# Tiles of 125 partitions that transfers fill or empty become 128 partitions high

## The chip, the cores and the metric

The kernel runs on one core of a Trainium2 chip. The metric is the device time of one execution in microseconds (us). The engines are TensorE (PE in the profile, its weight loads PEld), VectorE (DVE), ScalarE (ACT), GpSimd (POOL) and SyncE, whose queue (SPq) issues nearly all of the transfers. The transfers themselves are run by 16 DMA engines.

## What is computed

A graph layer over 1250 nodes with 1024 features and 20000 edges, sorted by destination, in float32:

```
xn  = layernorm(x)
x   = x + relu(agg(xn, edges) @ W + b) + mix(xn)      # graph convolution and 16-head linear attention
x   = x + ffn(layernorm(x))                            # gate/up/down with ternary weights, int8 activations
```

`agg` weights each edge by its normalised edge weight and by the degrees of its ends and sums over the edges of each destination. `mix` is attention with random Fourier features (256 of each of cosine and sine per head), without a softmax, and with an output projection `wo`. In the feed-forward part the three weight matrices are scaled by their mean magnitude and rounded to -1, 0 or 1.

## The kernel before

The 1250 rows are 10 tiles (NT) of 125 rows (TR), since 1250 = 10 x 125. Everything that is laid out by node or by edge row has 125 partitions; what is laid out by feature (transposed tiles, weights) has 128 (P). Four stages follow one another. Each is a block of its own: its SyncE program ends with waits for all of its stores, and only then does any engine begin the next stage.

- **Node stage** (`node_stage`). Ahead of its loop: SyncE loads the edge lists (`n_edget`), the first two x tiles (`n_xin`) and, through two buffers, the eight slices of W. VectorE takes the statistics of the first x tile (L300), ScalarE normalises it (L246), and behind it in ScalarE's order come the high parts of the eight W slices (L253); GpSimd subtracts to get the low parts of the first four (L214) and VectorE those of the last four (L380). A slice's low part frees its buffer for a next load. Meanwhile VectorE prepares edge tables step by step (L312 to L356). In the loop, for each tile: transposes, the product with W (L435), five windows of 25 destinations each of which builds a dense block of the adjacency matrix from one-hot matrices (L367, L370, L454). Stores: `xt_scr` (L165, 128 partitions), five of `at_scr` (L174) and `y_scr` (L178); load of the x tile after the next (L170).
- **Attention stage**. It reads `xt_scr`, writes `o_scr`, and all of its transfers have 128 partitions or are whole rows of feature layout. The diff doesn't touch it.
- **Output stage** (`output_stage`). Ahead of its loop: eight slices of `wo` through four buffers (L1174), split by ScalarE (L1218) and VectorE (L1244); GpSimd makes index tables (L1205 to L1212). In the loop, for each tile: 48 matmuls (L1333) of the attention's output `o_of` with `wo`, one-hot matrices of edge ends by VectorE (L1274 to L1281), 32 small matmuls on them for degrees and weight sums (L1340), the addition of x (L1290). SyncE's order in each tile is: load of a later `o_of` (L1187, 128 partitions, 500-byte pieces), load of a tile of `y_scr` into `y_sb` (L1189), load of a later x tile (L1192), store of the sum to the scratch tensor for the feed-forward stage (L1193). VectorE's order is: low part of the next `o_of` (L1262), the one-hot matrices of this tile, then L1290.
- **Feed-forward stage** (`feed_forward_stage`). It starts with loads in this order on SyncE: the first adjacency tile `f_araw` (L1468), `w_gate` (L1472), the second adjacency tile, the bias broadcast over the partitions (L1474), an x tile (L1465), `w_up` (L1476), an x tile. ScalarE's order is: high parts of y tiles 0 to 2 (L1525), high part of the first adjacency tile (L1521), y tiles 3 to 9, high part of the second adjacency tile, the sums of magnitudes of `w_gate` and `w_up` (L1530), the rounding of `w_gate` (L1534), then the square root for the first layernorm (L1571). TensorE's first sums (L1731) need the low part of the first adjacency tile (L1597). After two peeled steps comes a loop in which TensorE works without a break on L1748, L1767, L1775, L1781 and L1791. Results are stored from `o` (L1493), a part of the tile `f_raw1`.

The reading side of a stage's first tile looks like this:

```
sp.dma_start(xin[s][:, :], x[s * TR:(s + 1) * TR, :]).then_inc(s_x[s], 16)        # L151: 125 rows of 4096 bytes
sp.dma_start(at_scr[bass.ds(w, 1), :, :].rearrange("a p n -> p (a n)"),
             at[(s * WPT + q) % 2][:, :, :].rearrange("p j d -> p (j d)")
             ).then_inc(s_as[(s * WPT + q) % 2], 16)                               # L174: 125 rows of 1000 bytes
```

## Time and profile before

| | |
|---|---|
| runs | 1711.15 us median of 3 (1710.19 to 1711.88) |
| profiled execution | 1713.92 us, span from first to last instruction 1712.1 us |
| TensorE busy / weight loads | 1450.3 us (85%) / 1184.0 us (69%) |
| VectorE / ScalarE / GpSimd busy | 993.9 us (58%) / 742.4 us (43%) / 143.3 us (8%) |
| DMA | 106.16 MB in 48898 packets, mean 62 GB/s |
| mean granted TensorE clock | 0.931 of full speed |
| stages, by their first instructions | node 0, attention 351.6, output 1245.4, feed-forward 1423.6 us |

Busy shares are means over stages with different limits. TensorE is busy at 8 to 9 tenths inside the loops of all four stages and hardly at all at the seams between them; the seams are where one reads which wait ends last.

### The profile page before, as it was taken

To read this page: it belongs to the slowest core of one execution; us is meant where nothing else is said; L and a number is where in the kernel's file an instruction comes from. 1 tells how busy PE (TensorE), PEld (TensorE's weight loads), DVE (VectorE), ACT (ScalarE), POOL (GpSimd) and SP (SyncE) were. 2 spreads that over 40 slices of the span, in tenths; PEclk is the share of its full clock that TensorE was granted. 3 is DMA by queue.
4 is the path that set the end of the run, shared out by engine and by line. 5 is a ranking of instruction groups with operands and counts; after the bars stand their busy time and mean duration, and the time that the engine had idled before them with its cause. 6 is when DMAs were issued, how large, how long until landed. Compare 5 with 4: busy or idle time off the path is not lost. (4 is left out here: it accounts for less than half of the span.)

```text
span 1712.1 us, 29461 instructions
## 1 busy us (share of the span) xinstructions
PE 1450.3 (85%) x9818; PEld 1184.0 (69%) x9819; DVE 993.9 (58%) x1988; ACT 742.4 (43%) x1161; POOL 143.3 (8%) x248
## 2 busy tenths in 40 slices
PE   1887887849999999999999999999939983679994
PEld 1676776637796878869788796877828763556662
DVE  5776766734738466473754737557356563655553
ACT  2323232233646555555564645646420003545453
POOL 3343433400000000000000000000010000000000
PEclk9899899968999999999999999999969996899997
DMA  4212222160001000000000000000064445412221
GB/s 130 79 59 83 66 63 84 59 207 5 25 1 39 12 27 25 27 25 0 27 25 27 25 0 27 25 27 25 4 200 148 145 138 162 138 44 77 77 77 48
DMA packets 48898, 106.16 MB, mean 62 GB/s; under 512 B 15137, under 2 KB 29387, under 8 KB 48484
## 3 DMA queue, kind: packets, MB, share of 16 engines
q1 hardware_dynamic: 48868, 105.79, 19.5%
q8 instruction: 16, 0.26, 0.1%
q14 instruction: 14, 0.11, 0.0%
HBM read 73.93 MB, written 31.85 MB: 62 GB/s over the span
## 5 line engine op out<-in xcount | busy, mean ns | idle before, releaser
L1003 PE MATMUL a_psg<-a_x,a_wt 128*128 128x500 f32 (+1 forms) x1872 | 400.2, 365 | 14.5 <-DVE a_x L868 12.4
L1003 PEld LDWEIGHTS a_psg<-a_x,a_wt 128*128 128x128 f32 x1872 | 322.2, 195 | 73.7 <-issue 17.7
L879 DVE SCALAR_TENSOR_TENSOR a_r<-a_u,a_psf 125x512 f32<-125x512 f32 (+2 forms) x176 | 110.6, 628 | 183.0 <-ACT a_u L765 182.8
L367 DVE TENSOR_SCALAR n_ohs<-n_iotas,n_edget 125x1256 bf16<-125x1256 int16 x236 | 129.5, 549 | 66.6 <-issue 51.4
L765 ACT ACTIVATE a_u<-a_psf,a_cround 125x512 f32<-125x512 f32 (+2 forms) x176 | 112.8, 645 | 121.0 <-PE a_psf L1071 104.3
L1085 PEld LDWEIGHTS a_psa<-a_kv,a_qf 128*125 128x125 f32 x1280 | 145.3, 189 | 1.9
L1085 PE MATMUL a_psa<-a_kv,a_qf 128*125 128x65 f32 x1280 | 145.1, 271 | 0.0
L454 PE MATMUL n_psa<-n_ohd,n_ohs 125*128 125x75 bf16 x2320 | 107.8, 208 | 36.5 <-DVE n_ohd L370 32.5
L454 PEld LDWEIGHTS n_psa<-n_ohd,n_ohs 125*128 125x128 bf16 x2320 | 95.4, 104 | 43.8 <-DVE n_ohd L370 42.0
L274 ACT ACTIVATE n_sums<-n_psa 125x375 f32<-125x375 f32 x100 | 43.0, 482 | 179.0 <-PE n_psa L460 169.4
L1333 PE MATMUL o_pso<-o_wt,o_oh 128*125 128x512 f32 x480 | 117.0, 404 | 3.9 <-DVE o_oh L1262 3.9
L771 ACT ACTIVATE a_qf<-a_u,a_cquarter 125x512 f32<-125x512 f32 (+2 forms) x176 | 118.0, 670 | 0.0
L770 ACT ACTIVATE a_qf<-a_r 125x512 f32<-125x512 f32 (+2 forms) x176 | 102.8, 584 | 25.1 <-PE a_psa L1058 20.6
L1333 PEld LDWEIGHTS o_pso<-o_wt,o_oh 128*125 128x125 f32 x480 | 90.5, 190 | 26.2 <-issue 4.0
L435 PE MATMUL n_psy<-n_whi,n_xt 128*125 128x512 f32 x320 | 88.7, 416 | 14.1 <-DVE n_xt L389 14.1
L913 DVE TENSOR_TENSOR a_kl<-a_qf,a_kh 125x1024 fp32r<-125x1024 f32 x80 | 98.0, 1225 | 2.8
L1058 PE MATMUL a_psa<-a_kh,a_vh 125*65 125x512 f32 x160 | 65.5, 409 | 28.3 <-DVE a_kl L913 28.2
L370 DVE SCALAR_TENSOR_TENSOR n_ohd<-n_nodes,n_edget,n_wpart 125x75 bf16<-125x75 f32 x236 | 83.7, 355 | 5.0 <-POOL n_nodes L222 5.0
L435 PEld LDWEIGHTS n_psy<-n_whi,n_xt 128*125 128x125 f32 x320 | 59.1, 192 | 28.3 <-DVE n_xt L389 15.0
L1204 POOL MEMSET o_zero<- 1x125 bf16 x1 | 0.2, 194 | 892.2 <-POOLq L499 892.2
L882 DVE TENSOR_SCALAR a_u<-a_r 125x512 int32<-125x512 int32 (+2 forms) x176 | 70.5, 400 | 6.1
L1041 PE MATMUL a_psf<-a_bd,a_kt 128*125 128x512 f32 x240 | 68.8, 400 | 1.3 <-issue 1.2
(266 smaller groups left out, 2265.7 us busy)
## 6 DMA issues: line engine op xcount, KB each, us to landing
f_araw<-at_scr SPq DMA_DIRECT2D x12, 610.4 KB
at_scr<-n_at SPq DMA_DIRECT2D x50, 122.1 KB
n_xin<-in_x_dram SPq DMA_DIRECT2D x12, 500.0 KB
o_of<-o_scr SPq DMA_DIRECT2D x12, 500.0 KB, 15.1
o_x<-in_x_dram SPq DMA_DIRECT2D x12, 500.0 KB
f_xin<-x_scr SPq DMA_DIRECT2D x12, 500.0 KB
a_wraw<-in_wk_dram SPq DMA_DIRECT2D x10, 512.0 KB, 3.6
a_wraw<-in_wv_dram SPq DMA_DIRECT2D x10, 512.0 KB, 3.6
```

Of the source, the lines that this page charges most:

```text
L367: nc.vector.tensor_scalar(oh_s[par][:, h, :], iota_s[:, :], edge_t[:, 0, bass.ds(c, 1)], None, ALU.is_equal)
L370: nc.vector.scalar_tensor_tensor(out=oh_d[par][:, h, :].rearrange("p (m d) -> p m d", m=PARTS), in0=nodes[par][:, :, :], scalar=edge_t[:, ...
L435: ins = nc.tensor.matmul(ps_y[b][:, :], xt[s][:, part, k, :], w[:, k, b * 512:(b + 1) * 512], start=(m == 0 and k == 0), stop=(m == 2 and ...
L454: ins = nc.tensor.matmul(ps_a[par][j // 5][:, (j % 5) * PARTS * WIN:(j % 5 + 1) * PARTS * WIN], oh_s[par][:, h, j * TR:j * TR + P], oh_d[p ...
L765: nc.scalar.activation(ub[n % 2][0:rows, 0:size], fea[UNIT[n] % 3][0:rows, 0:size], ACT.Identity, bias=c_round[0:rows, 0:1]).then_inc(s_u, 1)
L770: nc.scalar.activation(sin_out, rb[n % 2][0:rows, 0:size], ACT.Sin, scale=-TWO_PI)
L771: nc.scalar.activation(cos_out, ub[n % 2][0:rows, 0:size], ACT.Sin, bias=c_quarter[0:rows, 0:1], scale=-TWO_PI).then_inc(s_sc, 1)
L879: nc.vector.scalar_tensor_tensor(out=r, in0=u, scalar=ROUND, in1=fea[UNIT[n] % 3][0:rows, 0:size], op0=ALU.subtract, op1=ALU.subtract).the ...
L913: nc.vector.tensor_tensor(kl[k][:, :, :], kf[k], kh[k][:, :, :].bitcast(F32), ALU.subtract).then_inc(s_kl, 1)
L1003: ins = nc.tensor.matmul(bank[:, 0:size], wt[:, m, pw, k, :], xa[:, px, k, o:o + size], start=(n == 0), stop=(n == MM - 1))
L1085: ins = nc.tensor.matmul(acc[h][0:TR, i * DV:(i + 1) * DV], qf[:, h, f, i * TR:(i + 1) * TR], kv[:, h, f, :], start=(f == 0), stop=(f == N ...
L1333: ins = nc.tensor.matmul(ps_o[2 * s + b], oh[s][:, po, k, :], wt[:, pw, k, b * 512:(b + 1) * 512], start=(a == 0 and k == 0), stop=(a == 2 ...
```

## The change

Every tile with 125 partitions that a transfer fills or empties gets 128 partitions, and the compute engines work on its first 125 through a view, as before. The scratch tensors and the inputs x and edges are padded to 128 rows per tile ahead of the launch, so that the other end of each transfer has 128 rows too. Where such a tile is stored without having been loaded (`n_y`, `n_at`, `o_xo`), GpSimd clears it once, with six memsets in all, so that the padding rows are defined. The store of the result (L1493) keeps its 125 rows, and so do all arithmetic, loops and the order of each queue.

```diff
--- node_stage
-        xin = [sb(f"n_xin{s}", [TR, D], F32) for s in range(2)]
+
+        xin_p = [sb(f"n_xin{s}", [P, D], F32) for s in range(2)]
+        xin = [a[0:TR, :] for a in xin_p]
...
-        ysb = [sb(f"n_y{s}", [TR, D], F32) for s in range(2)]
+        ysb_p = [sb(f"n_y{s}", [P, D], F32) for s in range(2)]
+        ysb = [a[0:TR, :] for a in ysb_p]
...
-        edge_t = sb("n_edget", [TR, 3, NCP], F32)
+        edge_p = sb("n_edget", [P, 3, NCP], F32)
+        edge_t = edge_p[0:TR, :, :]
...
-        at = [sb(f"n_at{s}", [TR, NT, WIN], F32) for s in range(2)]
+        at_p = [sb(f"n_at{s}", [P, NT, WIN], F32) for s in range(2)]
+        at = [a[0:TR, :, :] for a in at_p]
...
-            sp.dma_start(edge_t[:, :, 0:NC], edges).then_inc(s_edge, 16)
+            sp.dma_start(edge_p[:, :, 0:NC], edges).then_inc(s_edge, 16)
             for s in range(2):
-                sp.dma_start(xin[s][:, :], x[s * TR:(s + 1) * TR, :]).then_inc(s_x[s], 16)
+                sp.dma_start(xin_p[s][:, :], x[s]).then_inc(s_x[s], 16)
...
-                    sp.dma_start(xin[s][:, :], x[bass.ds(nxt * TR, TR), :]).then_inc(s_x[s], 16)
+                    sp.dma_start(xin_p[s][:, :], x[bass.ds(nxt, 1), :, :].rearrange("a p n -> p (a n)")
+                                 ).then_inc(s_x[s], 16)
...
-                                     at[(s * WPT + q) % 2][:, :, :].rearrange("p j d -> p (j d)")
+                                     at_p[(s * WPT + q) % 2][:, :, :].rearrange("p j d -> p (j d)")
...
-                                 ysb[s][:, :]).then_inc(s_ys[s], 16)
+                                 ysb_p[s][:, :]).then_inc(s_ys[s], 16)
...
@@ gpsimd
+            for s in range(2):
+                nc.gpsimd.memset(ysb_p[s][:, :], 0.0).then_inc(s_pad, 1)
+                nc.gpsimd.memset(at_p[s][:, :, :], 0.0).then_inc(s_pad, 1)
+            pool.wait_ge(s_pad, 4)
...
@@ scalar, ahead of the loop
+            act.wait_ge(s_pad, 4)
--- output_stage
-        xin = [sb(f"o_x{s}", [TR, D], F32) for s in range(2)]
-        xout = [sb(f"o_xo{s}", [TR, D], F32) for s in range(2)]
-        edge_t = sb("o_edge", [TR, 3, NC], F32)
+        xin_p = [sb(f"o_x{s}", [P, D], F32) for s in range(2)]
+        xin = [a[0:TR, :] for a in xin_p]
+        xout_p = [sb(f"o_xo{s}", [P, D], F32) for s in range(2)]
+        xout = [a[0:TR, :] for a in xout_p]
+        edge_p = sb("o_edge", [P, 3, NC], F32)
+        edge_t = edge_p[0:TR, :, :]
...
-                                 xout[s][:, :]).then_inc(s_st[s], 16)
+                                 xout_p[s][:, :]).then_inc(s_st[s], 16)
...
@@ gpsimd
             nc.gpsimd.memset(wpart[:, :, 0], 1.0).then_inc(s_cst, 1)
-            pool.wait_ge(s_cst, 4)
+            for s in range(2):
+                nc.gpsimd.memset(xout_p[s][:, :], 0.0).then_inc(s_cst, 1)
+            pool.wait_ge(s_cst, 6)
             nc.gpsimd.tensor_copy(iota_t[:, :, :], iota_t[:, :, :].bitcast(I32)).then_inc(s_cst, 1)
             nc.gpsimd.tensor_copy(iota_p[:, :, :], iota_p[:, :, :].bitcast(I32)).then_inc(s_cst, 1)
...
@@ vector
-            dve.wait_ge(s_cst, 6)
+            dve.wait_ge(s_cst, 8)
--- feed_forward_stage
-        bias = sb("f_bias", [TR, D], F32)
-        a_raw = [sb(f"f_araw{s}", [TR, WPT, NT, WIN], F32) for s in range(2)]
+        bias_p = sb("f_bias", [P, D], F32)
+        bias = bias_p[0:TR, :]
+        a_raw_p = [sb(f"f_araw{s}", [P, WPT, NT, WIN], F32) for s in range(2)]
+        a_raw = [a[0:TR, :, :, :] for a in a_raw_p]
...
-        xin = [sb(f"f_xin{s}", [TR, D], F32) for s in range(2)]
+        xin_p = [sb(f"f_xin{s}", [P, D], F32) for s in range(2)]
+        xin = [a[0:TR, :] for a in xin_p]
...
--- laid_out
+    def padded(a, axis):
+        return np.pad(a, [(0, P - TR if i == axis else 0) for i in range(a.ndim)])
+
     by_chunk = [a.astype(np.float32).reshape(NC, TR) for a in (src, dst, edge_weight)]
-    return {"x": x, "edges": np.stack([a.T for a in by_chunk], axis=1), "dst_rows": by_chunk[1], "gnn_w": L0_gnn_W,
+    return {"x": padded(x.reshape(NT, TR, D), 1), "edges": padded(np.stack([a.T for a in by_chunk], axis=1), 0), "dst_rows": by_chunk[1], "gnn_w": L0_gnn_W,
...
--- graph_layer
-    y_scr = scratch("y_scr", (NT, TR, D))
+    y_scr = scratch("y_scr", (NT, P, D))
...
-    at_scr = scratch("at_scr", (NW, TR, NT * WIN))
+    at_scr = scratch("at_scr", (NW, P, NT * WIN))
...
-    x1_scr = scratch("x1_scr", (NT, TR, D))
+    x1_scr = scratch("x1_scr", (NT, P, D))
...
-    with nc.sbuf_tensor("y_sb", [TR, NT, D], F32R) as y_sb, nc.sbuf_tensor("norm_sb", [TR, NT, 2], F32) as norm:
+    with nc.sbuf_tensor("y_sb", [P, NT, D], F32R) as y_sb, nc.sbuf_tensor("norm_sb", [TR, NT, 2], F32) as norm:
...
-        feed_forward_stage(nc, y_sb, at_scr, norm, x1_scr, gnn_b, w_gate, w_up, w_down, out)
+        feed_forward_stage(nc, y_sb[0:TR, :, :], at_scr, norm, x1_scr, gnn_b, w_gate, w_up, w_down, out)
```

## Rows read from the trace of the kernel before

**Rows 1.** Busy time by stretch: each engine, granted clock, DMA share, GB/s.

```profile
344.00:349.00 5.00, 0.00 (x0) 0.00 (x0) 0.00 (x0) 0.00 (x0) 0.00 (x0) 0.52 0.32 98
1408.00:1421.00 13.00, 0.00 (x0) 0.00 (x0) 2.06 (x11) 0.22 (x1) 0.00 (x0) 0.55 0.30 121
1245.00:1256.00 11.00, 0.00 (x0) 0.00 (x0) 4.75 (x4) 4.23 (x4) 4.80 (x6) 0.52 0.77 252
1340.00:1400.00 60.00, 57.52 (x335) 46.40 (x334) 36.49 (x38) 5.67 (x6) 0.00 (x0) 0.97 0.46 144
1424.00:1434.00 10.00, 0.00 (x0) 0.00 (x0) 3.67 (x3) 2.79 (x3) 0.33 (x2) 0.50 0.88 215
```

**Rows 2.** Transfers of 128 partitions: count, KB each, median us from issue to landing.

```profile
a_wraw<-in_wk_dram SPq DMA_DIRECT2D x10, 512.0 KB, 3.6
...
xt_scr<-n_xraw SPq DMA_DIRECT2D x10, 500.0 KB, 8.8
...
o_scr<-a_ot SPq DMA_DIRECT2D x8, 625.0 KB, 3.9
...
f_raw<-in_w_gate_dram SPq DMA_DIRECT2D x1, 2048.0 KB, 15.1
f_raw<-in_w_up_dram SPq DMA_DIRECT2D x1, 2048.0 KB, 20.7
```

**Rows 3.** Waits of SyncE's queue: who for whom, us, times, longest.

```profile
SPq L1198 <- DMA x_scr<-o_xo: 14.5, 1, 14.5
...
SPq L185 <- DMA y_scr<-n_y: 5.1, 1, 5.1
```

**Rows 4.** Start of the node stage in order of time: start, us, instruction, idle before.

```profile
11.79 0.69 DVE L300 BATCH_NORM_STATS2 n_bn<-n_xin 125x6 f32<-125x512 f32 x1 [11.65 <-DMA n_xin<-in_x_dram]
...
18.02 0.31 DVE L324 CAST n_wpart<-n_wrest 125x164 bf16<-125x164 f32 x1
18.37 2.29 DVE L325 TENSOR_TENSOR n_wrest<-n_wrest,n_wpart 125x164 f32<-125x164 f32 x1
...
18.06 4.79 POOL L214 TENSOR_TENSOR n_wlo<-n_wraw,n_whi 128x1024 fp32r<-128x1024 f32 x2 [14.05 <-ACT n_whi L253]
```

**Rows 5.** End of the node stage and start of the attention stage, in order of time.

```profile
343.56 0.26 SPq L178 DMA_DIRECT2D y_scr<-n_y  x1
...
351.75 0.52 POOL L694 MEMSET a_qf<- 128x512 f32 x1
```

**Rows 6.** Start of the output stage in order of time, GpSimd and VectorE.

```profile
1248.37 1.85 POOL L1212 CAST o_iotap<-o_iotap 125x2000 f32<-125x2000 int32 x1
...
1251.17 4.97 DVE L1244 TENSOR_TENSOR o_wt<-o_wraw,o_wt 128x1024 fp32r<-128x1024 f32 x4 [8.46 <-ACT o_wt L1218]
```

**Rows 7.** Loop of the output stage in order of time.

```profile
1283.84 11.37 PE L1333 MATMUL o_pso<-o_wt,o_oh 128*125 128x512 f32 x48
...
1322.99 11.38 PE L1333 MATMUL o_pso<-o_wt,o_oh 128*125 128x512 f32 x48
...
1392.98 11.36 PE L1333 MATMUL o_pso<-o_wt,o_oh 128*125 128x512 f32 x48
...
1405.65 2.04 PE L1340 MATMUL o_psh<-o_rhs,o_ohp 125*125 125x40 bf16 x32 [1.31 <-DVE o_rhs L1281]
...
1407.33 0.93 SPq L1193 DMA_DIRECT2D x_scr<-o_xo  x1
```

**Rows 8.** Start of the feed-forward stage in order of time.

```profile
1423.55 0.28 SPq L1468 DMA_DIRECT2D f_araw<-at_scr  x1
...
1434.33 1.27 ACT L1521 ACTIVATE f_ah<-f_araw 125x1250 fp32r<-125x1250 f32 x1 [7.54 <-DMA f_araw<-at_scr]
...
1460.59 3.62 ACT L1530 ACTIVATE f_wut<-f_raw 128x4096 bf16<-128x4096 f32 x1 [10.12 <-DMA f_raw<-in_w_up_dram]
...
1463.62 0.21 DVE L1682 BATCH_NORM_AGGREGATE f_mv<-f_bn 125x2 f32<-125x12 f32 x1
...
1467.80 0.28 ACT L1571 ACTIVATE f_std<-f_mv,f_eps 125x1 f32<-125x1 f32 x1
```

More of the change, by code:

```diff
@@ L113, in node_stage @@
         s_ident = sem("n_const")
+        s_pad = sem("n_cleared")
         s_split = sem("n_w_high")
@@ L1175, in _ @@
                 if k == KD - 1:
-                    sp.dma_start(edge_t[:, :, :], edges).then_inc(s_e, 16)
+                    sp.dma_start(edge_p[:, :, :], edges).then_inc(s_e, 16)
                     for s in range(2):
@@ L1179, in _ @@
                                      ).then_inc(s_o[s], 16)
-                        sp.dma_start(xin[s][:, :], x[s * TR:(s + 1) * TR, :]).then_inc(s_x[s], 16)
+                        sp.dma_start(xin_p[s][:, :], x[s]).then_inc(s_x[s], 16)
             for s in range(2):
@@ L1191, in _ @@
                     sp.wait_ge(s_add, (i * 2 + s) * 2 + 6)
-                    sp.dma_start(xin[s][:, :], x[bass.ds(nxt * TR, TR), :]).then_inc(s_x[s], 16)
+                    sp.dma_start(xin_p[s][:, :], x[bass.ds(nxt, 1), :, :].rearrange("a p n -> p (a n)")
+                                 ).then_inc(s_x[s], 16)
                     sp.dma_start(x1_scr[bass.ds(i * 2 + s, 1), :, :].rearrange("a p n -> p (a n)"),
-                                 xout[s][:, :]).then_inc(s_st[s], 16)
+                                 xout_p[s][:, :]).then_inc(s_st[s], 16)
             sp.wait_ge(s_hp, HIST_STEPS)
@@ L1460, in load_a @@
             def load_a(s, t):
-                sp.dma_start(a_raw[s][:, :, :, :].rearrange("p w j d -> p w (j d)"),
+                sp.dma_start(a_raw_p[s][:, :, :, :].rearrange("p w j d -> p w (j d)"),
                              at_scr[bass.ds(t * WPT, WPT), :, :].rearrange("w p n -> p w n")).then_inc(s_a[s], 16)
             def load_x(s, t):
-                sp.dma_start(xin[s][:, :], x1_scr[bass.ds(t, 1), :, :].rearrange("a p n -> p (a n)")).then_inc(s_x[s], 16)
+                sp.dma_start(xin_p[s][:, :], x1_scr[bass.ds(t, 1), :, :].rearrange("a p n -> p (a n)")).then_inc(s_x[s], 16)
             def first_a(s):
-                sp.dma_start(a_raw[s][:, :, :, :].rearrange("p w j d -> p w (j d)"),
+                sp.dma_start(a_raw_p[s][:, :, :, :].rearrange("p w j d -> p w (j d)"),
                              at_scr[s * WPT:(s + 1) * WPT, :, :].rearrange("w p n -> p w n")).then_inc(s_a[s], 16)
@@ L1473, in _ @@
             first_a(1)
-            sp.dma_start(bias[:, :], gnn_b.rearrange("(a n) -> a n", a=1).broadcast_to([TR, D])).then_inc(s_nb, 16)
+            sp.dma_start(bias_p[:, :], gnn_b.rearrange("(a n) -> a n", a=1).broadcast_to([P, D])).then_inc(s_nb, 16)
             load_x(0, 0)
```

## The prediction

> **What bounds the kernel now.** I read the stretches first. TensorE is busy 57.52 of 60 us even in the slower half of the output loop [rows 1], so inside the loops there is little to win; the seams between the stages stand empty, and there I asked what the transfers do. Two stretches have only 125-row transfers left to finish: the end of the node stage and the end of the output stage. In them the mean DMA share is 0.32 and 0.30 [rows 1]. Of 16 engines that is 5.1 and 4.8: five engines work and eleven are idle, at 98 and 121 GB/s. Where 128-row transfers of weights run, the share is 0.77 at 252 GB/s [rows 1], which at a full share would be 327 GB/s. So a busy engine moves some 20 to 25 GB/s in either case, and the 125-row transfers are slow because only five engines carry them. A 128-row transfer uses the five as well, behind what is queued on them: a 128-row store takes 3.9 us in the attention stage, where no 125-row transfer runs, and 8.8 us in the node stage [rows 2].
>
> The Trainium skill says the same of the cause (DMA: Bandwidth & Descriptors, "Why a DMA increments its semaphore by 16 and not by 1"): the number of engines is the largest up to 16 that divides the slowest dimension of both ends, which makes 5 of 125 and 16 of 128. The two shares agree. If the rule did not hold here, the sum below would be near nothing; that case is the second rival.
>
> So the change should shorten each touched transfer's moving time to about 5/16. What that is worth is read where a transfer ends a wait, and these are four places.
>
> **1. Start of the node stage: 5.4 us.** VectorE stands for 11.65 us until the first x tile lands [rows 4], behind the edge lists on the same five engines. After the change 80 + 246 + 524 KB stand in the line up to it: 0.85 MB at 327 GB/s is 2.6 us. The issue is at about 2.3 us, and 2 us is what is left of a 512 KB load of 3.6 us [rows 2] when 1.6 us of moving is taken off. I take it as landed at 6.3 us. From there everything shifts by 5.4 us together: the normalising, behind it in ScalarE's order the W slices, GpSimd's subtractions from 18.06 [rows 4], whose loads through two buffers have the queue to themselves and keep their 3.5 us. Bounds: 3.6 us after the issue at best (5.9 us, gain 5.8), 8.8 us at worst (11.1 us, gain 0.6).
>
> The four memsets stand ahead of GpSimd's first subtraction. A 128x512 one takes 0.52 us [rows 5], so 128x1024 about 1.0 and 128x250 about 0.3, in all 2.6 us. GpSimd sat idle for 14.05 us before 18.06 [rows 4], so from 4.0; it is done at 6.6, and the first subtraction now wants to start at 12.6. They cost nothing with 6 us in hand, and 2.6 us if that cover were gone. ScalarE's new wait is ahead of its loop at about 37 us and never waits; behind it would be the whole loop.
>
> **2. End of the node stage: 3.3 us.** The last `y_scr` store is issued at 343.56 [rows 5]; SyncE waits for it last, for 5.1 us [rows 3], and the next stage's first memsets run from 351.6 [rows 5]. With 0.8 us for the change of stages, as between the landing at 1422.8 and 1423.55 below, it took 7.2 us. At 128 rows the nearest row is the 3.9 us of the 128-row store with nothing before it. Gain 3.3; 0 if it takes the 8.8 us of the other one. In the node loop no wait ends with a transfer, so its other transfers win nothing.
>
> **3. Output stage: 16.5 us.** Its loop starts tiles at 1283.84 and, three tiles later, at 1322.99 [rows 7]: 13.05 us each, TensorE without a break. From there the load of `o_of` comes ever later, VectorE's one-hot matrices stand behind it in its order, and the last tile starts at 1392.98. Eight tiles at 13.05 us would have put it at 1283.84 + 104.4 = 1388.2, which is 4.7 us; TensorE's idle 1.31 us for the last one-hot matrices [rows 7] goes with it, together 6.0. Each tile moves 2.06 MB, which at 144 GB/s (share 0.46) [rows 1] fills 14.3 us, more than the 13.05; at 327 GB/s it is 6.3 us, so TensorE becomes the bound again and the loads are covered.
>
> After the last addition SyncE waits 14.5 us for the store issued at 1407.33 [rows 3, 7], which lands at 1422.8. After the change it has only the x load before it: 1.05 MB at 327 GB/s is 3.2 us, plus the 2 us, so 5.0 in place of 15.5. The next stage then starts 10.5 us after the 6.0, in all 16.5. Bounds for that store: 3.9 and 8.8 us, so 12.7 to 17.6 for the stage. The degree arithmetic, which ends 3 us after TensorE, stays just below.
>
> Against this stand the two memsets of 1.0 us each ahead of GpSimd's two casts. The long cast moves from 1248.37 to about 1250.4 and ends at 1252.3, while VectorE's first subtraction of `wo` wants to start at 1251.17 [rows 6]. VectorE has been held by GpSimd before: L325 took 2.29 us beside L214, where L324 of the same width took 0.31 [rows 4]. So up to 1.1 us is lost on the line that leads to the first product. The last `wo` slice, though, no longer shares engines with the 125-row edge and x loads behind it, which may return 1 to 2 us. I put both at nothing, and carry 1.2 us either way.
>
> The Trainium skill has this hold as a lock on a port pair that VectorE and GpSimd share (SBUF — State Buffer, "SBUF: two separate sides"), the loser blocked for the whole instruction. By it the loss is the 1.1 us in full; by the row it is the same, and only the return is open.
>
> **4. Start of the feed-forward stage: 9.4 us.** Two waits follow one another. The first adjacency tile lands 10.8 us after its issue, and ScalarE's L1521 waits 7.54 us for it [rows 8]. With the 2 us of it fixed, 8.8 x 5/16 = 2.8 gives 4.8 us: gain 6.0, up to TensorE's first sums and from there to VectorE's L1682, which ended at 1463.83, 40.3 us into the stage, and would now at 34.3. But ScalarE was later still: `w_up` landed 37.0 us in, then three of its passes, and L1571 ran 44.25 us in, 7.2 us after the landing [rows 8]. Up to and with `w_up` 6.3 MB are issued. At 215 GB/s at a share of 0.88 [rows 1] the full rate is 244 GB/s: 25.8 us and 2 of latency make 27.8; at 327 GB/s it is 21.3. L1571 then runs at the later of 34.3 and landing + 7.2 (28.5 to 35.0). I take 34.8: gain 9.4. The next steps to the loop are a chain of ScalarE and VectorE work on ternary weights that shifts whole; `w_down` had some 4 us in hand. Bounds: 7 (first tile at 7.5 us) to 10.5.
>
> The loop after it is TensorE's alone, and the last store keeps 125 rows: nothing at either.
>
> **Sum.** 5.4 + 3.3 + 16.5 + 9.4 = 34.6 us. Against the profiled execution's own 1713.92 us (span 1712.1) that is 1679.3; it lay 2.8 us over the median of the runs, 1711.15, so for the runs 1676.5. Bounds of the four terms: 0.6 + 0 + 12.7 + 7 less 1.2 is 19 us (1692); 5.8 + 3.3 + 17.6 + 10.5 plus 1.2 is 38 (1673). A TensorE clock that falls in other stretches moves it by 2 or 3 us either way.
>
> **Rivals.**
> - *The weights hold the feed-forward start.* If the 2 MB transfers are bound by something other than the five engines, `w_up` still lands 37 us in, and term 4 is gone: 1686. For it: they are 128 rows high already, and took 15.1 and 20.7 us [rows 2]. Against: 20.7 is counted behind five 125-row and one 2 MB transfers. Chance 0.10.
> - *The height is not what picks the engines,* or the memory side is the limit. Then all four terms are gone: 1711, or some tenths more for 2.4% more bytes. Against it stand 0.32 and 0.30. Chance 0.03.
> - *Slower: VectorE is held by the memsets and casts.* Place: the output stage's first subtractions, 1.1 us, and the node stage's first statistics, up to 0.3. It decides only if the four gains come to less than 1.4 us; that needs the rival above as well, and gives 1713. A larger loss would have to come from all sixteen engines writing into SBUF beside the compute engines; but L1333 takes 11.36 to 11.38 us for 48 matmuls early and late in the output loop [rows 7], where the engines in use are full. Chance 0.02.
>
> **Chances and range.** Forecast 0.85, first rival 0.10, the others 0.05. A measurement of this kernel tells 0.2% (3.4 us) from no change. Faster 0.95, same 0.03, slower 0.02. The range, with the clock's wandering and the first rival at its edge, is 1669 to 1687.
>
> **What would show it.** Right: share near 0.3 gone at both ends of stages; VectorE's first statistics at 6 to 7 us; the seam waits of SyncE at 2 and 5 us instead of 5.1 and 14.5; output tiles at 13.05 us to the end; ScalarE's wait for `w_up` short or gone; L1571 about 35 us into its stage. Wrong: shares of 0.3 in the same stretches; a new wait for `w_up` above 4 us; tiles above 13.3 us; VectorE's L1244 starting at 1.1 us or more after ScalarE's L1218 beyond what is shifted. The forecast would fail most if a seam's store has a fixed part far above 2 us.

## The result, and the profile after

The changed kernel takes 1660.57 us (median of 4 runs, 1658.54 to 1662.29) against 1711.44 us for the kernel before (1710.19 to 1711.88, 4 runs), a ratio of 0.970 with a 95% interval of 0.969 to 0.972: 50.9 us faster. The prediction was 1676.5 us, 34.6 us faster, with a range down to 1669. The time lies outside it: the sign and four gains were right, and a fifth gain of some 15 us was ruled out in a sentence. The profiled execution of the kernel after took 1658.54 us (span 1656.8) and is the fastest of its runs, that of before lay over its median; so the two spans differ by 55.3 us, and the stage figures below add up to that; 4.4 us of it are the scatter of single executions.

The stages, each from its first instruction to that of the next one. The node loop runs from ScalarE's first pass over x of the loop to the last `y_scr` issue, the output part to the last `x_scr` issue.

| part | before | after | gain | predicted |
|---|---|---|---|---|
| node stage up to its loop | 42.82 | 37.48 | 5.3 | 5.4 |
| node loop | 300.74 | 285.24 | 15.5 | 0 |
| last `y_scr` store and change of stage | 8.01 | 3.13 | 4.9 | 3.3 |
| attention stage | 893.79 | 891.65 | 2.1 | 0 |
| output stage to its last store | 161.97 | 155.38 | 6.6 | 6.0 |
| that store and change of stage | 16.22 | 5.51 | 10.7 | 10.5 |
| feed-forward stage | 288.55 | 278.41 | 10.1 | 9.4 |

The same stretches of the kernel after as in [rows 1], in the columns given there: the end of the node stage, the end and the start of the output stage, its loop, and the start of the feed-forward stage.

```profile
326.50:331.00 4.50, 1.32 (x7) 1.36 (x8) 0.00 (x0) 0.14 (x1) 0.63 (x7) 0.50 0.91 313
1373.50:1377.50 4.00, 0.00 (x0) 0.00 (x0) 2.20 (x12) 0.22 (x1) 0.00 (x0) 0.61 0.82 254
1217.50:1229.00 11.50, 0.00 (x0) 0.00 (x0) 5.99 (x4) 4.72 (x5) 6.54 (x8) 0.50 0.70 249
1310.00:1365.00 55.00, 55.00 (x334) 45.29 (x333) 37.73 (x39) 5.43 (x5) 0.00 (x0) 1.00 0.53 170
1379.00:1390.00 11.00, 4.34 (x10) 3.45 (x11) 9.57 (x8) 9.84 (x10) 0.29 (x1) 0.50 0.97 352
```

The wait for the output stage's last store has a share of 0.82 in place of 0.30, and the start of the feed-forward stage, where 128-row weights had run behind 125-row tiles, 0.97 at 352 GB/s in place of 0.88 at 215. In the output loop TensorE is now busy for all of 55 us.

The transfers, as in [rows 2]. Not only those that the diff touches are shorter: `xt_scr`, `w_gate` and `w_up` were 128 rows high before, and they no longer share engines with 125-row ones.

```profile
o_of<-o_scr SPq DMA_DIRECT2D x12, 500.0 KB, 6.0
y_scr<-n_y SPq DMA_DIRECT2D x10, 512.0 KB, 2.7
x_scr<-o_xo SPq DMA_DIRECT2D x10, 512.0 KB, 5.0
xt_scr<-n_xraw SPq DMA_DIRECT2D x10, 500.0 KB, 3.2
f_raw<-in_w_gate_dram SPq DMA_DIRECT2D x1, 2048.0 KB, 8.9
f_raw<-in_w_up_dram SPq DMA_DIRECT2D x1, 2048.0 KB, 15.6
```

SyncE's waits for stores, against [rows 3]; the last one, for the 125-row store of results that was left alone, is as it was.

```profile
SPq L1520 <- DMA out_dram<-f_raw: 5.8, 1, 5.8
SPq L1214 <- DMA x_scr<-o_xo: 4.3, 1, 4.3
...
SPq L192 <- DMA y_scr<-n_y: 0.8, 1, 0.8
```

The start of the node stage, the last `y_scr` store and the first subtractions of the output stage, in order of time, against [rows 4 to 6].

```profile
5.10 0.94 POOL L218 MEMSET n_y<- 128x1024 f32 x1
5.99 0.30 POOL L219 MEMSET n_at<- 128x250 f32 x1
6.32 0.69 DVE L312 BATCH_NORM_STATS2 n_bn<-n_xin 125x6 f32<-125x512 f32 x1 [6.18 <-DMA n_xin<-in_x_dram]
...
12.35 2.36 POOL L225 TENSOR_TENSOR n_wlo<-n_wraw,n_whi 128x1024 fp32r<-128x1024 f32 x1 [6.05 <-ACT n_whi L264]
...
322.72 0.33 SPq L185 DMA_DIRECT2D y_scr<-n_y  x1
...
1222.26 1.86 POOL L1230 CAST o_iotap<-o_iotap 125x2000 f32<-125x2000 int32 x1
1222.60 5.99 DVE L1262 TENSOR_TENSOR o_wt<-o_wraw,o_wt 128x1024 fp32r<-128x1024 f32 x4 [7.58 <-ACT o_wt L1236]
```

The first x tile lands at 6.3 us; the memsets end at the same moment, and GpSimd still waits 6.05 us before its first subtraction. In the output stage the group of four subtractions takes 5.99 us against 4.97 in [rows 6]: the first is held by the cast.

The output loop against [rows 7]: tiles 13.05 us apart to the last one, and the last store.

```profile
1281.86 11.37 PE L1351 MATMUL o_pso<-o_wt,o_oh 128*125 128x512 f32 x48
...
1321.01 11.38 PE L1351 MATMUL o_pso<-o_wt,o_oh 128*125 128x512 f32 x48
...
1360.18 11.37 PE L1351 MATMUL o_pso<-o_wt,o_oh 128*125 128x512 f32 x48
...
1371.39 1.99 PE L1358 MATMUL o_psh<-o_rhs,o_ohp 125*125 125x40 bf16 x32
1372.88 0.38 SPq L1209 DMA_DIRECT2D x_scr<-o_xo  x1
```

The start of the feed-forward stage against [rows 8]. The adjacency tile is waited for 1.16 us instead of 7.54, `w_up` 0.95 us instead of 10.12, and what ScalarE's square root (L1592, L1571 before) now waits for is VectorE's statistics.

```profile
1378.39 0.39 SPq L1489 DMA_DIRECT2D f_araw<-at_scr  x1
...
1382.80 1.27 ACT L1542 ACTIVATE f_ah<-f_araw 125x1250 fp32r<-125x1250 f32 x1 [1.16 <-DMA f_araw<-at_scr]
...
1397.06 3.62 ACT L1551 ACTIVATE f_wut<-f_raw 128x4096 bf16<-128x4096 f32 x1 [0.95 <-DMA f_raw<-in_w_up_dram]
...
1412.22 0.29 ACT L1592 ACTIVATE f_std<-f_mv,f_eps 125x1 f32<-125x1 f32 x1 [0.75 <-DVE f_mv L1703]
```

**Where the fifth gain sits.** Most of it sits at one place in each tile of the node loop: VectorE ends the statistics of the next tile (L307) and starts the first one-hot matrix of the next window (L367). Before, first VectorE, then SyncE's queue around it:

```profile
73.04 0.16 DVE L307 SCALAR_TENSOR_TENSOR n_nmr<-n_mv,n_rstd 125x1 f32<-125x1 f32 x1
76.87 0.55 DVE L367 TENSOR_SCALAR n_ohs<-n_iotas,n_edget 125x1256 bf16<-125x1256 int16 x1 [3.68 <-issue]
```

```profile
69.42 0.26 SPq L178 DMA_DIRECT2D y_scr<-n_y  x1
70.43 0.35 SPq L165 DMA_DIRECT2D xt_scr<-n_xraw  x1
71.03 2.25 SPq L170 DMA_DIRECT2D n_xin<-in_x_dram  x1
```

After, at the same place of the same tile:

```profile
67.69 0.16 DVE L319 SCALAR_TENSOR_TENSOR n_nmr<-n_mv,n_rstd 125x1 f32<-125x1 f32 x1
69.65 0.55 DVE L379 TENSOR_SCALAR n_ohs<-n_iotas,n_edget 125x1256 bf16<-125x1256 int16 x1 [1.80 <-issue]
```

In the nine tiles that have a store of y ahead of this place the gap was 2.8 to 3.7 us (29.2 in sum) and is 1.4 to 1.8 us (13.6). In the first tile, which has none, it is 1.04 us in both. That is 15.6 us of VectorE's time. TensorE's gap behind it, ahead of its first product with the new one-hot matrix, goes from 31.1 to 17.9 us over the same tiles. The waits by engine say it too, VectorE and TensorE of before and then of after (who for whom, us, times, longest):

```profile
DVE n_ohs L367 <- issue: 51.4, 42, 3.7
PE n_psa L454 <- DVE n_ohd L370: 32.5, 15, 4.0
```

```profile
DVE n_ohs L379 <- issue: 29.5, 37, 1.8
PE n_psa L466 <- DVE n_ohd L382: 20.0, 17, 2.3
```

"Issue" is idle time for which the profile shows no releaser. What VectorE's instruction stream holds there is `window_range` in `build`: a `value_load` of one word of `table`, which lies in SBUF, into a register, and the arithmetic that unpacks it. It is no compute instruction and counts as neither busy nor waiting, but the trace has it by name, as a TENSOR_LOAD of VectorE's sequencer that reads `n_table`. In the tile shown, first before and then after (times in ns):

```profile
L139 DVEq TENSOR_LOAD <-n_table x1: 2623/2623/2623, 73.2 to 73.2; - x1
```

```profile
L145 DVEq TENSOR_LOAD <-n_table x1: 748/748/748, 67.8 to 67.8; - x1
```

In the first tile the load takes 0.34 us in both kernels. In the nine others it takes 1.7 to 2.6 us before (19.7 in sum) and 0.3 to 0.75 us after (4.1). The 15.6 us by which the gaps shrink are thus the load itself; the rest of the gap, with the arithmetic, is 1.06 and 1.05 us in each.

The loop's 15.5 us, as TensorE sees them, are not all of this kind. The whole node loop before and then after, in the columns of [rows 1]:

```profile
42.82:343.56 300.74, 253.69 (x3028) 203.38 (x3028) 208.44 (x535) 88.33 (x181) 122.42 (x200) 0.92 0.22 70
```

```profile
37.48:322.72 285.24, 250.23 (x3028) 200.43 (x3028) 210.19 (x535) 88.34 (x181) 121.75 (x200) 0.95 0.21 75
```

TensorE's waits for one-hot matrices are 12.5 us shorter (32.5 against 20.0). Another 3.5 us is busy time: the same 3028 matmuls take 253.69 us at a mean granted clock of 0.92 and 250.23 us at 0.95. In four other executions of the new loop, or of one with 126 rows, they take 250.4 to 251.6 us at 0.93 to 0.94. No run here separates that part from the waits, so why the clock was higher stays open.

### The profile page after: what moved, and what is told of

Read it like the earlier page. It is cut to its first block and busy times, and to the rows that moved or that the text cites. A ratio compares the mean times of both kernels' runs of the same rounds, so it can differ in the third digit from the quotient of the medians.

```text
span 1656.8 us, 29478 instructions
## 1 busy us (share of the span) xinstructions
PE 1444.6 (87%) x9818; PEld 1180.3 (71%) x9819; DVE 996.2 (60%) x1988; ACT 742.5 (45%) x1161; POOL 146.8 (9%) x254
## 5 line engine op out<-in xcount | busy, mean ns | idle before, releaser
L1015 PEld LDWEIGHTS a_psg<-a_x,a_wt 128*128 128x128 f32 x1872 | 322.6, 196 | 71.7 <-issue 15.6
L466 PEld LDWEIGHTS n_psa<-n_ohd,n_ohs 125*128 125x128 bf16 x2320 | 93.8, 103 | 32.5 <-DVE n_ohd L382 31.0
L447 PE MATMUL n_psy<-n_whi,n_xt 128*125 128x512 f32 x320 | 87.1, 410 | 14.4 <-DVE n_xt L401 14.4
```

Source lines behind the costliest of these rows:

```text
L447: ins = nc.tensor.matmul(ps_y[b][:, :], xt[s][:, part, k, :], w[:, k, b * 512:(b + 1) * 512], start=(m == 0 and k == 0), stop=(m == 2 and ...
L466: ins = nc.tensor.matmul(ps_a[par][j // 5][:, (j % 5) * PARTS * WIN:(j % 5 + 1) * PARTS * WIN], oh_s[par][:, h, j * TR:j * TR + P], oh_d[p ...
L1015: ins = nc.tensor.matmul(bank[:, 0:size], wt[:, m, pw, k, :], xa[:, px, k, o:o + size], start=(n == 0), stop=(n == MM - 1))
```

## The experiments

All ran beside the kernel before, whose median in the three sets of runs was 1713.78, 1714.18 and 1712.62 us. Where two variants are compared by stage, the table's stretches are used. Stretches that a variant does not touch show the scatter of single executions: over the kernel after and the experiments with 128-row (or nearly so) loops the node loop of unchanged code lies between 285.2 and 286.6 us, the output loop between 155.4 and 156.4, and the attention stage between 890.0 and 895.3.

### 1. The register load ahead of the tile's work

If the gap is the register load, it is cured by a load that is under way before the tile's subtractions and statistics, whatever the height of the transfers. One edit, made once in the kernel before and once in the kernel after:

```
-            def build(par, w):
+            def build(par, w, ahead=None):
...
-                first, visits, before = window_range(dve, w)
+                first, visits, before = ahead or window_range(dve, w)
...
                     t = i * 2 + s
+                    ahead = window_range(dve, dve.snap(t * WPT + 1))
...
-                        build((s * WPT + q + 1) % 2, dve.snap(t * WPT + q + 1))
+                        build((s * WPT + q + 1) % 2, dve.snap(t * WPT + q + 1), ahead if q == 0 else None)
```

In the kernel before:

> The kernel before, with VectorE's register load of the window word for the first window of each tile moved ahead of the tile's own work in the node loop; nothing else. Theory A (the unforecast 15.5 us of the node loop are VectorE's register load out of SBUF, which lasts longer while transfers are under way, and which only in this place has no queued work to hide it): the idle time ahead of the first one-hot matrix of a tile falls from 3.0 to 3.7 us to about 0.5 to 1 us, and the kernel is 15 to 22 us faster than before (1689 to 1696). Theory B (what is late there is the fetching of code behind a branch): the gap stays at 3 us and the time within 3 us of before.

In the kernel after:

> The changed kernel with the same move of the register load. Theory A: the gap of 1.4 to 1.8 us falls to about 0.5 us or less and the kernel is 8 to 12 us faster than the changed one (1649 to 1653 against 1660.6). Theory B: no change, 1658 to 1663.

The first took 1692.07 us (1691.07 to 1694.8), ratio 0.988 (0.986 to 0.990); the second 1650.67 us (1648.58 to 1653.48), ratio 0.963 (0.961 to 0.964), 9.9 us below the kernel after. VectorE at the place of the gap, first in the edited kernel before, then in the edited kernel after:

```profile
73.16 0.16 DVE L307 SCALAR_TENSOR_TENSOR n_nmr<-n_mv,n_rstd 125x1 f32<-125x1 f32 x1
73.94 0.55 DVE L367 TENSOR_SCALAR n_ohs<-n_iotas,n_edget 125x1256 bf16<-125x1256 int16 x1 [0.63 <-issue]
```

```profile
68.02 0.16 DVE L319 SCALAR_TENSOR_TENSOR n_nmr<-n_mv,n_rstd 125x1 f32<-125x1 f32 x1
68.81 0.55 DVE L379 TENSOR_SCALAR n_ohs<-n_iotas,n_edget 125x1256 bf16<-125x1256 int16 x1 [0.63 <-issue]
```

The gap is 0.63 us in both (0.27 in the first tile), although in the first one the five-engine transfers run as before. That is what theory A says, and both times lie in its ranges. The node loop is 280.4 us there and 277.4 us in the second: with the load moved, the height of the transfers is worth 3.0 us in the loop, and 15.5 us without. The loads of the other windows stand where they stood, and ahead of their one-hot matrices there is still more "issue" with the 125-row transfers: 31.7 us of it in all, against 21.9. So the missed gain went for the most part through this load. TensorE's sequencer reads the same table for itself, and its load for the same window of each tile was stretched too: the ten take 16.9 us before and 6.6 after. In the edited kernel before they still take 17.1 us while the loop is 20.3 us shorter, so those loads were not what the loop waited for.

### 2. Which transfers stretch it

Each of the next four undoes the height for some of the transfers of the node loop. Where a store goes back to 125 rows, the padding rows of its scratch tensor are stored once ahead of the loop. All three kinds together:

```
+            sp.dma_start(y_scr[:, TR:P, :].rearrange("t p n -> p t n"),
+                         ysb_p[0][TR:P, :].unsqueeze(1).broadcast_to([P - TR, NT, D])).then_inc(s_rest, 16)
...
-                    sp.dma_start(xin_p[s][:, :], x[bass.ds(nxt, 1), :, :].rearrange("a p n -> p (a n)")
+                    sp.dma_start(xin_p[s][0:TR, :], x[bass.ds(nxt, 1), 0:TR, :].rearrange("a p n -> p (a n)")
...
-                        sp.dma_start(at_scr[bass.ds(w, 1), :, :].rearrange("a p n -> p (a n)"),
+                        sp.dma_start(at_scr[bass.ds(w, 1), 0:TR, :].rearrange("a p n -> p (a n)"),
...
-                    sp.dma_start(y_scr[bass.ds(i * 2 + s, 1), :, :].rearrange("a p n -> p (a n)"),
-                                 ysb_p[s][:, :]).then_inc(s_ys[s], 16)
+                    sp.dma_start(y_scr[bass.ds(i * 2 + s, 1), 0:TR, :].rearrange("a p n -> p (a n)"),
+                                 ysb_p[s][0:TR, :]).then_inc(s_ys[s], 16)
```

> The changed kernel with the three transfers inside the node loop (x load, at_scr store, y_scr store) back at 125 rows; all else stays 128 rows high, and the padding rows of the scratch tensors are stored once ahead of the loop. If the height of the loop's transfers is the cause of the 15.5 us: gap back at 3 to 3.7 us and 1674 to 1678, plus some 4 us for the seam at the stage's end: 1676 to 1682. If the gain of the loop comes from elsewhere (placement of the tiles in SBUF, clock phases): 1662 to 1667, the seam alone.

It took 1679.75 us (1677.08 to 1680.76), ratio 0.979 (0.977 to 0.981). The gap is back at 2.9 to 3.7 us in eight of nine tiles (1.7 in the other), the node loop at 301.25 us, the seam behind it at 7.94. (The padding stores themselves wait 12.0 us ahead of the loop, of which 2 us show.)

The store of y alone:

> The changed kernel with only the y_scr store of the node loop back at 125 rows (padding rows stored once ahead of the loop). Theory: VectorE's register load is slowed by 125-row transfers that are under way when it is issued, and the y_scr store is issued some 4 us ahead of it: gap 2.5 to 3 us, some 8 us slower in the loop, plus 4 us at the seam, which this store ends: 1670 to 1674. If it is the x load, issued 2 us ahead, that does it: gap 1.5 us and only the seam, 1664.

1675.27 us (1672.66 to 1676.87), ratio 0.977 (0.974 to 0.980). The node loop takes 295.28 us, 10.0 more than in the kernel after, the seam 6.61 instead of 3.13. The gap is 2.6 to 2.7 us in seven of nine tiles. In its transfers `xt_scr`, still 128 rows high and issued right behind the store of y, is back at 8.3 us. The time lies a little above the expected 1670 to 1674, the gap within what was expected:

```profile
66.98 0.16 DVE L324 SCALAR_TENSOR_TENSOR n_nmr<-n_mv,n_rstd 125x1 f32<-125x1 f32 x1
69.48 0.55 DVE L384 TENSOR_SCALAR n_ohs<-n_iotas,n_edget 125x1256 bf16<-125x1256 int16 x1 [2.34 <-issue]
```

The x loads of the loop alone:

> The changed kernel with only the x load of the node loop back at 125 rows. Theory: gap 2.5 to 3.5 us, 8 to 15 us slower than the changed kernel, 1668 to 1675. If the y_scr store does it: 1660 to 1662.

1662.85 us (1662.79 to 1663.01), ratio 0.970 (0.968 to 0.973); the loop 288.69 us, 3.4 more. The time is in neither of the two expected ranges, but the gap decides for the second: it is 1.4 to 2.0 us, hardly more than in the kernel after.

The `at_scr` stores alone:

> The changed kernel with only the five at_scr stores of each tile of the node loop back at 125 rows. They move a quarter as much each, one is issued 4 us ahead of the register load and done by then: gap 1.5 us, within 2 us of the changed kernel but for 1 us of the padding store ahead of the loop, 1660 to 1664. If any 125-row transfer does it: gap 3 us and 1675.

1664.90 us (1662.26 to 1666.75), ratio 0.971 (0.969 to 0.974), again just above what was expected; the loop 289.74 us, 4.5 more, with gaps between 1.4 and 2.3 us, where 1.5 was expected.

The variants side by side, all in us and each from one profiled execution: VectorE's first load in each of the nine tiles, summed; TensorE's waits for one-hot matrices; the busy time of its 3028 matmuls; the mean granted clock of the loop; the loop.

| node loop | nine loads | TensorE waits | TensorE busy | clock | loop |
|---|---|---|---|---|---|
| before | 19.7 | 32.5 | 253.7 | 0.92 | 300.7 |
| after | 4.1 | 20.0 | 250.2 | 0.95 | 285.2 |
| all three at 125 | 18.4 | 31.1 | 253.7 | 0.93 | 301.3 |
| `y_scr` at 125 | 13.3 | 28.5 | 251.6 | 0.93 | 295.3 |
| `at_scr` at 125 | 7.3 | 23.0 | 250.5 | 0.95 | 289.7 |
| x at 125 | 4.5 | 20.0 | 253.1 | 0.93 | 288.7 |

The store of y accounts for 9.2 of the 14.3 us of load time that come back with all three, and for 8.5 of the 11.1 us of TensorE's waits. It is issued 3.2 to 6.4 us ahead of the load in the kernel before, and `xt_scr`, issued right behind it, is still on its way when the load comes: it lands 3.5 to 7.5 us after the load's start. In the kernel after, `xt_scr` has landed by then, or lands within 0.6 us, in five of the nine tiles, and the load takes 0.31 to 0.32 us; in the other four it lands 0.9 to 1.3 us after the load's start, and the load takes 0.46 to 0.75 us. The `at_scr` stores add 3.2 us of load time. The x load adds 0.4 us and nothing to the waits: its 3.4 us in the loop are almost all busy time of TensorE at a lower clock, so they did not come through the register load. Unchanged loops scatter by 1.4 us in this measure, so 2 us of the 3.4 are above the scatter, and their cause stays open.

### 3. Is it the height of 128, or the number of engines?

All padded transfers at 126 rows, and at 127:

```
+HP = 126
...
-        xin_p = [sb(f"n_xin{s}", [P, D], F32) for s in range(2)]
+        xin_p = [sb(f"n_xin{s}", [HP, D], F32) for s in range(2)]
...
-    y_scr = scratch("y_scr", (NT, P, D))
+    y_scr = scratch("y_scr", (NT, HP, D))
...
```

> The changed kernel with all padded tiles and scratch tensors 126 partitions high in place of 128. If the number of engines is the largest divisor up to 16 (14 for 126): all gains stay, 1660 to 1666, with a DMA share near 0.88 where only these transfers run. If a full height of 128 is what matters: back to about 1711.

At 126 rows: 1664.53 us (1661.57 to 1667.17), ratio 0.970 (0.968 to 0.972), 4.0 us above the kernel after. Its profiled execution, the slowest of its four, is 8.6 us longer than that of the kernel after: 2.3 us of it lie in the attention stage, where scatter reaches that far, 2.7 in the feed-forward stage, and 1.2 in the seam behind the node loop. The gap is 1.4 to 1.9 us; `xt_scr` takes 4.2 us. While its last `y_scr` store moves alone, the share is 0.86, which is 13.8 of 16 engines:

```profile
324.50:326.00 1.50, 0.00 (x0) 0.00 (x0) 0.00 (x0) 0.00 (x0) 0.00 (x0) 0.70 0.86 276
```

> The kernel after, with all padded transfers at 127 rows instead of 128 (126 rows gave 1664.5 us). If the height sets the number of engines by its largest divisor, as 125 rows by five and 126 by fourteen, 127 rows, a prime, go by one engine: each such transfer takes some five times what it took at 125 rows, the DMA share in those stretches is near 0.06, and the kernel takes over 2 ms. If rows are merely spread over what engines there are with a small loss away from 128, it takes 1660 to 1670 us.

At 127 rows, one more than that: 3031.79 us (one run). SyncE's waits for the last stores, and the stretch in which it waited for the last `x_scr` store:

```profile
SPq L1215 <- DMA x_scr<-o_xo: 32.7, 1, 32.7
...
SPq L193 <- DMA y_scr<-n_y: 19.5, 1, 19.5
```

```profile
2341.00:2372.00 31.00, 0.00 (x0) 0.00 (x0) 0.00 (x0) 0.00 (x0) 0.00 (x0) 0.50 0.06 26
```

A share of 0.06 is one engine of 16, at 26 GB/s; at that rate the 508 KB of a `y_scr` store take some 20 us, as the 19.5 us waited. So 125, 126, 127 and 128 rows do not form a slope. What counts is the number of engines: five (0.30 and 0.32 in [rows 1]), some fourteen (0.86), one (0.06), and sixteen (0.96 from 323.5 to 324.5 us of the kernel after). The rule named in the prediction (the Trainium skill, DMA: Bandwidth & Descriptors, "Why a DMA increments its semaphore by 16 and not by 1") makes 14 of 126 and gives 127 partitions as an example of 1. The 0.06 and the 0.86 agree.

VectorE's register load in this kernel says something too:

```profile
L146 DVEq TENSOR_LOAD <-n_table x50: 300/306/592, 87.0 to 712.9; - x50
```

With one engine busy at the first load of every tile (share 0.07), that load takes 0.30 to 0.34 us, as short as any. Slow transfers as such do not stretch it.

### 4. The terms of the sum, one by one

The feed-forward stage's loads of adjacency, x1 and bias back at 125 rows:

```
-                             at_scr[bass.ds(t * WPT, WPT), :, :].rearrange("w p n -> p w n")).then_inc(s_a[s], 16)
+                             at_scr[bass.ds(t * WPT, WPT), 0:TR, :].rearrange("w p n -> p w n")).then_inc(s_a[s], 16)
...
-                sp.dma_start(xin_p[s][:, :], x1_scr[bass.ds(t, 1), :, :].rearrange("a p n -> p (a n)")).then_inc(s_x[s], 16)
+                sp.dma_start(xin_p[s][0:TR, :], x1_scr[bass.ds(t, 1), 0:TR, :].rearrange("a p n -> p (a n)")).then_inc(s_x[s], 16)
```

> The changed kernel with the loads of the feed-forward stage (adjacency tiles, x, bias) back at 125 rows. The prediction's fourth term, 9.4 us, should come back in full (the profile after shows 10.1): 1669 to 1672, w_up landing 37 us into the stage again. If the weights hold themselves: 1660 to 1663.

1669.15 us (1667.37 to 1671.36), ratio 0.974 (0.971 to 0.976), 8.6 us above the kernel after. ScalarE waits 6.87 us for the first adjacency tile and 9.8 us for `w_up`, which is 128 rows high in this kernel as in all others; `w_up` lands 36.8 us into the stage, as expected, and the square root comes 44.0 us into it, as the 44.25 of [rows 8], instead of 33.8. So the weights were late because of the 125-row tiles ahead of them.

The output stage's x, y, x1 and edge transfers back at 125 rows:

```
-                    sp.dma_start(y_sb[:, bass.ds(i * 2 + s, 1), :].rearrange("p a n -> p (a n)").bitcast(F32),
-                                 y_scr[bass.ds(i * 2 + s, 1), :, :].rearrange("a p n -> p (a n)")).then_inc(s_y, 16)
+                    sp.dma_start(y_sb[0:TR, bass.ds(i * 2 + s, 1), :].rearrange("p a n -> p (a n)").bitcast(F32),
+                                 y_scr[bass.ds(i * 2 + s, 1), 0:TR, :].rearrange("a p n -> p (a n)")).then_inc(s_y, 16)
...
-                                 xout_p[s][:, :]).then_inc(s_st[s], 16)
+                                 xout_p[s][0:TR, :]).then_inc(s_st[s], 16)
```

> The kernel after, with the output stage's loads of x, y and x1, the edge nodes' store and the x1 store back at 125 rows (the three padding rows of the x1 scratch are stored once, apart). If the output stage's gain is the earlier first tile and the shorter stores, as the prediction had it: the stage goes from 160.9 us back to 176 to 179, the wait for the x1 stores from 4.3 to about 14.5, and the kernel takes 1676 to 1679 us. If part of those 17.3 us comes from elsewhere (a tile's own work sped up), the stage comes back to 165 to 170 us only and the kernel to 1665 to 1670.

1678.00 us (1675.06 to 1680.11), ratio 0.979 (0.977 to 0.981), 17.4 us above the kernel after. Its last store and change of stage take 16.31 us, 10.8 more than after (16.22 before), and SyncE's wait is back. The kernel's time is in the first expected range; the stage takes 180.6 us, 1.6 more than the 179 expected at most:

```profile
SPq L1219 <- DMA x_scr<-o_xo: 14.0, 1, 14.0
```

The loop part takes 164.29 us, 8.9 more than after; 6.6 of that is what the change gave, 1.35 come ahead of the first product (24.85 us into the stage instead of 23.50), where this variant has its one padding store, a wait of 11.9 us. Its last tiles drift from 13.05 to 14.0, 14.5, 14.3 and 14.4 us, as the bytes of a tile demand.

### 5. The memsets that I had priced at nothing

```
             for s in range(2):
                 nc.gpsimd.memset(xout_p[s][:, :], 0.0).then_inc(s_cst, 1)
```

These lines moved behind GpSimd's two casts:

> The kernel after, with POOL's two memsets of the output stage's x tiles issued behind the casts of the output weights instead of ahead of them. If they hold VectorE's first subtraction of that stage (2.59 us instead of 1.24) and that lies on the path: the first of the four is 1.24 us again, and the stage and the kernel are 1.0 to 1.4 us faster (1659.2 to 1659.6 us). If the held subtraction is hidden by the wait for the first products, or the memsets only hold something else: within 0.3 us of the kernel after.

```profile
1226.28 2.42 DVE L1262 TENSOR_TENSOR o_wt<-o_wraw,o_wt 128x1024 fp32r<-128x1024 f32 x2 [7.53 <-ACT o_wt L1236]
```

The first two subtractions take 1.21 us each, though the two memsets now run beside them (from 1226.08 to 1227.92 us): the hold is gone. Nothing follows from it. The last of the eight starts 17.9 us into the stage (it is 17.9 in the kernel after too), because it waits for the loads through ScalarE; the first product comes 23.5 us in, in both. The kernel took 1658.67 us (1655.69 to 1663.04), ratio 0.967 (0.966 to 0.969), and its profiled stage 161.3 us against 160.9. The median is 1.9 us below that of the kernel after, outside both expected ranges, but inside the two spreads, and no stretch shows it. (The casts are those of the index tables, not of weights as the expectation calls them.)

### 6. All that the runs suggest, together

The early register load, the memsets behind the casts, and the store of results, the last with 125 rows, issued in two parts in every tile (the expectation speaks of the last tile alone):

```
+RA = 112
...
-                    sp.dma_start(out[bass.ds(b * TR, TR), :], o[s]).then_inc(s_st[s], 16)
+                    sp.dma_start(out[bass.ds(b * TR, RA), :], o[s][0:RA, :]).then_inc(s_st[s], 16)
+                    sp.dma_start(out[bass.ds(b * TR + RA, TR - RA), :], o[s][RA:TR, :]).then_inc(s_st[s], 16)
```

> The kernel after with three things together: the node loop's register load ahead of the tile's work, the memsets behind the casts, and the last tile's store of results issued as 112 rows and 13 rows. From the runs so far the first gives 1650.7 us; the second adds up to 1 us; the third should bring the wait at the end from 5.8 us to about 3, since both parts go by more engines than 125 rows do. Sum: 1646 to 1649 us. If the end's wait is not set by the number of engines, 1649 to 1651.

1647.07 us (1646.28 to 1648.9), ratio 0.961 (0.960 to 0.963): 13.5 us below the kernel after, and the fastest here. The wait at the end:

```profile
SPq L1523 <- DMA out_dram<-f_raw: 2.3, 1, 2.3
```

It was 5.8 us. Those 3.5 us are of the size of the 3.6 us between this kernel and the one with the early load alone (1650.67 us), though the two profiled feed-forward stages differ by 2.2 us only (276.6 and 278.7), and each kernel's runs spread over 2.6 us or more. Rows that can't be padded can be cut into parts that many engines carry.

## Why the prediction was wrong

**The mechanism: right.** Five of 16 engines by the shares of [rows 1], all 16 after; the runs at 126 and 127 rows (shares 0.86 and 0.06) show that it is the number and not the height.

**Start of the node stage: right.** 5.3 us of 5.4; x landed at 6.3, the memsets were done then, and GpSimd had 6.05 us in hand.

**End of the node stage: right in kind, under-sized.** 4.9 us instead of 3.3. I had taken 3.9 us for the store, from another one [rows 2]; it takes 2.7 us in the median of ten, and the whole seam 3.1. The run with the store of y back at 125 rows has it at 6.6.

**The step that failed:** "In the node loop no wait ends with a transfer, so its other transfers win nothing." It gained 15.5 us. The statement is true of waits on semaphores, and that is all I had looked for. An earlier step had already closed the question: "inside the loops there is little to win" was read from the output loop, where TensorE is busy 57.52 of 60 us, while in the node loop it is busy 253.7 of 300.7 us. In each of nine tiles VectorE stood some 3 us under the name "issue", in all 51.4 us for the one-hot matrices, the second largest entry of VectorE's waits, and TensorE waited for the result. Of that idle time 19.7 us were the loads of one word from SBUF into a register, which got longer while stores were on their way; after the change they are 4.1 us. The sign was in the trace of before: the same load took 0.34 us in the first tile, where no store of y was moving, and 1.7 to 2.6 in the nine others. Moving the load alone gave 20.3 us in the loop of the kernel before; with it moved, the height was worth 3.0. Of the 15.5 us, 12.5 are TensorE's shorter waits for these matrices and 3.5 its shorter busy time at a higher granted clock, for which the runs give no cause.

**The attention stage: nothing, as predicted.** The 2.1 us are not the change's: thirteen executions whose attention code is the same spread over 890.0 to 895.3 us.

**Output stage: right.** 17.3 us of 16.5, in its two parts 6.6 of 6.0 and 10.7 of 10.5; undoing the height there cost 17.4. The hold of VectorE happened as feared (1.35 us: a first subtraction of 2.59 us instead of 1.24). I had set it against a return from the loads. The run with the memsets moved shows that it is hidden altogether behind the wait for the last `wo` slices. The rule on the port pair (the Trainium skill, SBUF — State Buffer, "SBUF: two separate sides") agrees with the hold itself: the first subtraction starts at 1222.60, 0.34 us behind the cast that ends at 1224.1, and ends at 1225.2, 1.1 us behind it, where alone it takes 1.24 us in all. The run with the memsets moved shows no price of it on the path.

**Feed-forward start: right.** 10.1 us of 9.4. The adjacency chain ended 33.8 us into the stage (I had 34.3), and `w_up` landed 18.7 us in, earlier than both my values of 21.3 and 27.8: the share was 0.97, and the rate 352 GB/s, above the 327 that I had taken as full. So the weights had some room, the rival that lets them hold the start had no part, and the term hung on the first adjacency tile. Here the right size is in part luck: my 34.8 us came from a landing of `w_up` between two values that were both too late. (The loads up to `w_up` are 6370 KB of 1024 bytes, so 6.5 MB and not 6.3, which would have put both values later still.)

**The rivals.** None of the three came. The range reached down to 1669 because its lower end added only the best cases of the four terms (1673) and some us for the clock; without the node loop's gain the four measured terms, 37.6 us, would have given about 1673.5. A term that was put at exactly nothing had no bound of its own in the range.

## What to carry to other kernels

Idle time that the profile puts down to "issue" isn't a fixed cost: find out what the instruction stream holds there, and whether the same gap is shorter where fewer transfers run. A register load from SBUF belongs ahead of the work it can hide behind; here it took 0.3 us undisturbed and up to 2.6 us while a store was held up behind a five-engine one. Pad tiles to 128 partitions, or cut them into parts with many engines; here 126 rows were nearly as good (4.0 us more), and with 127 rows the kernel took 3032 us.

## What the runs showed of the hardware

- A load of one word from SBUF into a register takes 0.30 us at the shortest. VectorE's first load of a tile took 1.7 to 2.6 us in the kernel before, 0.3 to 0.75 us after, and 0.34 us in the first tile of both, with no store of y moving. The Trainium skill (DMA: Bandwidth & Descriptors, "Latency and other measured facts") gives some 600 ns as the floor of `tensor_load`; the trace shows half of that for the instruction that it calls TENSOR_LOAD, and the measurement decides.
- What stretches it is neither the share of busy engines nor five-engine transfers as such. The share is 0.47 during the 3.6 us gap at 73.2 us of the kernel before, and 0.97 during the 1.8 us gap of the kernel after. In the variant with x at 125 rows the five-engine load of x is on its way at every one of these loads (issued 2 to 5 us earlier; share 0.32 from 155.5 to 156.5 us), and they take 0.30 to 0.32 us in the five tiles where `xt_scr` has landed or lands within 0.5 us. With one engine busy at 127 rows they take 0.30 to 0.34 us. Where a store out of SBUF of 16 engines (`xt_scr`) was held up behind a five-engine one, they took 1.0 to 2.6 us, but for one tile in each of two variants (0.6 and 0.7). Whether the direction of a transfer decides, or what queues where, wasn't tried and stays open.
- 128-row transfers behind 125-row ones pay for them: `xt_scr` 8.8 us against 3.2, and 8.3 with the store of y alone at 125 rows.
- Issuing costs more when few engines carry a transfer: with 127 rows SyncE's own issue of an `x_scr` store took 19.7 us, with 128 rows 0.4.
